# Reordered odd-block copies, low-part subtractions and one sign sum in a convolution and matrix-product kernel

**Profile.** How to read it: one execution, slowest core, us unless ns; L and a number is a source line. 1 busy time by engine, 2 the same in 40 slices (tenths; PEclk the granted TensorE clock), 3 DMA queues, 4 the chain that set the end, 5 groups by cost and what they waited for, 6 DMA issues and landing times. The chain is left out here.

```text
span 187.5 us, 2763 instructions
## 1 busy us (share of the span) xinstructions
PE 168.9 (90%) x914; PEld 140.9 (75%) x914; DVE 139.2 (74%) x180; ACT 71.4 (38%) x68; POOL 37.6 (20%) x43
## 2 busy tenths in 40 slices
PE   7599999999569999998889969998899978999892
PEld 2487889897569889986788848885898867886681
DVE  5634576969983898767996399757996699777862
ACT  4201996253840229302590328412860333105000
POOL 4220600004602150004500433013500450000000
PEclk9859999999957999999999999999999999999999
DMA  5677497876979962789628885796948650805005
GB/s 218 127 145 278 184 188 193 198 178 97 275 166 250 234 245 88 169 256 218 254 38 223 244 176 219 172 253 147 329 91 245 117 229 12 202 13 224 0 0 224
DMA packets 27485, 33.38 MB, mean 178 GB/s; under 512 B 3536, under 2 KB 19856, under 8 KB 27472
## 3 DMA queue, kind: packets, MB, share of 16 engines
q1 hardware_dynamic: 22176, 25.63, 50.4%
q10 hardware_dynamic: 4912, 6.78, 12.9%
q0 software_dynamic: 384, 0.81, 1.9%
HBM read 10.06 MB, written 8.40 MB: 98 GB/s over the span
## 5 line engine op out<-in xcount | busy, mean ns | idle before, releaser
L642 DVE SCALAR_TENSOR_TENSOR x_nat<-ps_A,scale_col,x_nat 128x512 f32<-128x512 f32 x27 | 20.2, 748 | 17.5 <-PE ps_A L822 17.1
L483 ACT CAST hi<-sums 128x1024 fp32r<-128x1024 f32 x14 | 14.7, 1049 | 38.9 <-DVE sums L621 19.8
L399 POOL TENSOR_TENSOR set<-x_blk 128x512 f32<-128x512 f32 x12 | 12.8, 1088 | 79.2 <-DMA x_blk<-x_phase 79.2
L440 ACT COPY x_phase<-x_nat 128x1032 f32<-128x1032 f32 x13 | 26.9, 2103 | 1.5 <-DMA x_nat<-x 1.5
L803 PE MATMUL ps_conv<-toeplitz,w_bytes 128*128 128x128 f32 x144 | 20.2, 304 | 5.4 <-DVE y_two L595 5.4
L803 PEld LDWEIGHTS ps_conv<-toeplitz,w_bytes 128*128 128x128 f32 x144 | 19.0, 215 | 6.3 <-DVE y_two L595 6.1
L822 PE MATMUL ps_A<-sign_T,hi 128*128 128x512 f32 x80 | 22.7, 405 | 0.9 <-DVE x_nat L642 0.9
L822 PE MATMUL ps_A<-sign_T,lo 128*128 128x512 f32 x80 | 22.0, 396 | 0.0
L399 POOL TENSOR_TENSOR w_bytes<-x_blk 128x512 f32<-128x512 f32 x12 | 16.8, 1422 | 22.3 <-DMA x_blk<-x_phase 22.3
L631 DVE TENSOR_TENSOR lo<-y_sum,hi 128x1024 fp32r<-128x1024 f32 (+1 forms) x14 | 14.6, 1044 | 7.8 <-ACT hi L483 7.8
L822 PEld LDWEIGHTS ps_A<-sign_T,hi 128*128 128x128 f32 x80 | 14.8, 192 | 4.3 <-issue 1.3
(11 more groups left out here) (108 smaller groups left out, 242.8 us busy)
## 6 DMA issues: line engine op xcount, KB each, us to landing
x_nat<-x SPq DMA_DIRECT2D x16, 512.0 KB, 4.5
out<-x_nat SPq DMA_DIRECT2D x15, 512.0 KB, 2.9
x_blk<-x_phase SPq DMA_DIRECT2D x118, 64.5 KB, 3.2
y_sum<-y_two ACTq DMA_DIRECT2D x48, 128.0 KB, 3.3
w_bytes<-w_bool SPq DMA_DIRECT2D x2, 512.0 KB, 6.7
shift<-shift_dram POOLq DMA_DIRECT2D x2, 256.0 KB, 4.8
x_blk<-x_phase ACTq DMA_DIRECT2D x6, 64.5 KB, 3.7
x_blk<-x_phase POOLq DMA_DIRECT2D x4, 64.5 KB, 3.0
```

Of the source, the lines that this page charges most:

```text
L399: nc.gpsimd.tensor_tensor(dif[r][:, e], x_blk[r][:, :, e:e + M:2], x_blk[r][:, :, e + 1:e + 1 + M:2][:, :, 0:K], ALU.subtract).then_inc(di ...
L440: nc.scalar.copy(x_phase[r][:, :, 0:M + 1], line(d, r, 0, PAD + L + PAD).rearrange("r (m q) -> r q m", q=B)).then_inc(phase_ok[r], B)
L483: nc.scalar.copy(parts(hi_all, k), group(k)).then_inc(hi_ok[k], 1)
L642: nc.vector.scalar_tensor_tensor(there, bank[b], scale2_col[:, :], there, ALU.mult, ALU.add).then_inc(summed[k], 1)
```

**Starting point.**

| what | value |
|---|---|
| median of 3 runs | 193.15 us (189.35 to 194.82) |
| profiled execution, its own time | 189.35 us |
| its span | 187.5 us |
| its mean granted TensorE clock | 0.964 of full |
| TensorE busy | 168.9 us (90%) |
| VectorE busy | 139.2 us (74%) |
| ScalarE busy | 71.4 us (38%) |
| GpSimd busy | 37.6 us (20%) |

**Reference program.**

```python
out = lax.conv_general_dilated(x, weight, window_strides=(1,), padding=[(4, 4)],
                               dimension_numbers=('NCH', 'OIH', 'NCH'), feature_group_count=4)
y = out + jnp.einsum('nd,od->no', c, c_weight)[:, :, None] + bias[None, :, None]
w = kernel.astype(x.dtype) * 2.0 - 1.0           # kernel is boolean, 1024 x 1024
result = x + scale * jnp.einsum('bsi,if->bsf', y, w)   # x is (32, 64, 1024) float32
```

**Change tried.** On ScalarE the copy of the odd blocks for the first half of a double (`odd_blocks(d + 2, 0)`, at the end of a step before the high part of A) becomes `odd_blocks(d + 1, 0)` in the next step, behind the high part of A22. The high part of A22 now precedes that of S3 and S4. On VectorE the low part of S1 and S2 goes from behind the two C11 sums to between S3 and S4. The sum that makes the sign matrix T4 goes from the end of the first double to step 1, behind both `fast_y`.

```diff
 # ScalarE
             def step(d):
+                high_part("A22", d)
+                if runs(d, 2) and d > 1:
+                    odd_blocks(d + 1, 0)
                 high_part("S34", d)
                 if runs(d, 2):
                     odd_blocks(d + 1, 1)
-                high_part("A22", d)
                 if runs(d, 4):
                     to_phases(d + 2, 0)
                     to_phases(d + 2, 1)
                 if runs(d, 2):
                     to_parity(d + 1, 0)
                     to_parity(d + 1, 1)
-                if runs(d, 4):
-                    odd_blocks(d + 2, 0)
-                if runs(d, 2):
                     high_part("A", d + 1)
                     high_part("S12", d + 1)
 # VectorE
                 plain_sum("E")
                 low_part("S12", 1)
+
+            def last_signs():
+
                 dve.wait_ge(sign_ok["B21"], KH)
                 dve.wait_ge(plain_done, len(PLAIN))
-                for u in (LOW, HIGH):
+                for u in (slice(0, KH // 2), slice(KH // 2, KH)):
                     sign_sums("T4", plain("B21", u), ALU.subtract, plain("T2", u), u)
 
             def step(d):
                 if d > 1:
                     sum_up("C21_A", d - 1)
                     combine("S3", d)
+                    low_part("S12", d)
                     combine("S4", d)
                 sum_up("C11_P2", d)
                 sum_up("C11_P1", d)
-                if d > 1:
-                    low_part("S12", d)
                 if runs(d, 2):
                     fast_y(d + 1, 0)
                 low_part("A22", d)
                 if runs(d, 2):
                     fast_y(d + 1, 1)
+                if d == 1:
+                    last_signs()
                 sum_up("C12_A", d)
                 low_part("S34", d)
```

**Predicted.** The prediction took TensorE to bound the kernel: 187.5 - 4.8 - 6.1 - 1.9 + 0.6 gave 175.3 us of span, 177 us of time; with before's median 3.8 us above its profiled execution, it expected 180 us, range 175.5 to 186.

**Outcome.** New time over old: 0.936, so faster.

The changed kernel takes 177.87 us in the median of 4 runs (176.73 to 178.03), against 191.25 us for the kernel before (189.34 to 194.82, 4 runs). The ratio is 0.936, with a 95% interval of 0.929 to 0.943. It is faster by 6.4%. The profiled execution took 177.82 us and spans 176.0 us, where the one of before spans 187.5 us.

The account below looks back on a forecast made before the run.

Parts of the forecast that it names:

- TensorE bounds the kernel.: Whole kernel: TensorE, busy for 90% of the span, sets the time and in the steps stops only where VectorE is late.
- T4, 4.8 us, for the wait behind it and the slow clock: Step 1, second convolution: a 3.54 us wait and half clock cost about 6.1 us; less 1.3 us remaining, gain 4.8 us.
- T4 behind the y operations: Step 1 after the move: T4 delays the sum freeing bank A for P7; short waits for y and bank A, 1.3 us.
- The odd blocks, 6.1 us by five waits of P1 for the C21 sum: ScalarE's copy moved: VectorE's chain starts up to 1.93 us sooner, covering five waits of P1, 6.1 us in all.
- The smaller waits for y, 1.9 us, "mostly go too": TensorE's waits for y, 5.4 less 3.5 us, come from the same lateness and mostly go: 1.9 us gained.
- The low part of S1 and S2, a cost of 0.6 us at the end: VectorE, ahead of C11: makes C11 later, hidden by a convolution except in the last step, costing 0.6 us.

**Why the prediction was right.**

**The main cause is that VectorE's chain starts sooner, because ScalarE no longer waits for the blocks ahead of the high part of A.** Moving that one copy behind the high parts, with nothing else changed, gave a ratio of 0.963 (0.955 to 0.972), about 7 us, and ScalarE's whole new order gave 0.963 (0.958 to 0.968) too. With only the copy moved the high part of A started 3.9 to 4.2 us after P6, the first product behind the convolution, in steps 2 to 5, where it had been 7.2 to 7.8 us. Moving T4 alone gave 0.982 (0.976 to 0.988), about 3.4 us, and on top of ScalarE's order about 4.0 us. Together they make 0.942, and the whole change 0.936.

Point by point:

- *The time.* Summing the waits that should go gave a span of 175.3 us; it was 176.0 us. The predicted time was 180 us in 175.5 to 186, with 0.89 for faster by over 2%; it was 177.87 us. The median of before stood 3.8 us above its profiled execution; 3 us were put on for that (3.8 would have made 181), and they were not needed: all four runs lie between 176.73 and 178.03 us. That the sum came so near is in part luck. The copy and the smaller waits were put at 8.0 us and moving the copy gained about 7, T4 was put at 4.8 us and gained 4.0 behind it, and the low part was put down as a cost of 0.6 us where it cost next to nothing and may have gained 1 us.
- *"TensorE bounds the kernel."* This premise missed, though the sum came out. TensorE was busy for 90% of the span, but it wasn't what set the pace. With 14 matmuls that nobody reads in its 3.5 us wait of step 1 the clock stayed full, TensorE came 3.1 us sooner to the next product, and the kernel took 1.003 (0.999 to 1.006) of the time before, 190.65 us. The Trainium skill, "Perfetto Trace Analysis", section "Identifying the Most-Contended Engine", says that matmul busy % is not a good measure of how close TensorE is to its roofline. No run here measures the roofline; what this case shows is that 90% busy did not make TensorE the engine that the rest waited for.
- *T4, 4.8 us, for the wait behind it and the slow clock.* Moving it alone won 3.4 us, and 4.0 us once the copy was out of the way. The reason given, a wait and a slow clock on TensorE, was right as a description of the rows: the wait fell from 3.54 to 0.41 us and the 24 matmuls from 5.49 to 2.94 us. It was wrong about what they were worth: giving the clock back alone gained nothing. What counts is that VectorE takes out the first y 3.2 us sooner, so that, with ScalarE's new order in both, the high part of A of the next step comes at 56.07 instead of 60.62 us.
- *T4 behind the y operations.* 1.3 us were put down for what remains. There were 0.41 us ahead of the convolution, and P7 started some 0.3 us late for bank A: 1.24 us after the four matmuls ahead of it, where such groups follow each other in 0.93 us.
- *The odd blocks, 6.1 us by five waits of P1 for the C21 sum.* The mechanism held in kind. The size was misread: one of the five waits, 0.94 us at 174.13 us, was not P1's wait for the C21 sum but P6's for the C11 sum in the last step, with no convolution between. That wait can't go, and it is still there after (1.1 us). Four waits, 5.2 us, could go, and with the whole change they went. The copy by itself didn't cover them: with it alone, 0.71 and 1.68 us stayed, the larger one behind 2.60 us in which VectorE stood before S1, a sum of y, as y landed late. That y could be late in the place of the blocks was not in the account.
- *The smaller waits for y, 1.9 us, "mostly go too".* Only 0.6 us went: 1.3 us remain, in three waits of 0.42 us (a fourth, of 0.41 us, is the one in step 1). The three stand in the steps in which S4 takes 1.52 us instead of 0.68 us, beside GpSimd's work on blocks; in the two steps with an S4 of 0.68 us there is none.
- *The low part of S1 and S2, a cost of 0.6 us at the end.* There was next to none: P6 of the last step waits 1.06 us, and 0.94 us before. Without this part the ratio was 0.942 (0.937 to 0.946) against 0.936 (0.929 to 0.943) with it, so it may even help a little; that isn't settled.

Before, the steps went round a ring: phase copies, block transfers, the copy of the odd blocks, the high part of A queued behind it, VectorE's sums, the next phase copies. That is the likely reason why gains in TensorE's first step vanished before. From the phase copies of step 1 on, four turns took 21.3 us each in the mean before (19.8 to 23.0), 21.5 us with the filling matmuls alone and 21.0 us with T4 alone, whatever was won ahead of them; with the copy alone moved it was 19.9 us and after the whole change 19.2 us. With ScalarE's order alone it was still 21.1 us, in a profiled execution that was the slowest of five. The ring isn't the only one: with the copy moved and the filling added, the gain still didn't come (0.963 again). A second ring, through y, its transfer and VectorE's sums, is argued from the traces, by waits for y that came in the place of those for blocks, and was not tried by itself.

**What to carry to other kernels.**

When a busy engine waits a little in each step, fill one of its waits with work that nobody reads: if the time doesn't move, something else sets the pace, here a ring of waits through several engines, and time won on the busy engine at that place is worth nothing. In an engine's fixed order, look for an instruction that waits long for something wanted only much later, here 7.4 us for blocks wanted in the next step, and see what stands behind it. Check each wait of a total by its own row before the total goes into a sum.

**What the runs showed of the hardware.**

- VectorE and GpSimd slow each other when both read SBUF. The low part of A took 2.05 us beside GpSimd's differences and 1.22 us without, a sum of 128x512 took 1.52 to 1.54 us instead of 0.68, and GpSimd's pair of differences 3.03 us instead of 2.06. VectorE's operation on PSUM and x took 0.73 to 0.75 us in either case. T4 itself fell from 3.20 to 2.35 us by going to a time in which GpSimd is idle. The Trainium skill, "SBUF — State Buffer", section "SBUF: two separate sides", calls this an exclusive lock on a shared pair of ports, taken by VectorE operations with two SBUF inputs; the traces agree in which operations are slowed.
- The faster chain met GpSimd more often: the block differences of the first half rose from 12.8 us in all before to 17.9 us after, while those of the second half fell from 16.8 to 15.2 us, and VectorE's 14 sums of y rose from 0.78 to 0.98 us each. TensorE's step after goes with it: from P6 to P6 it took 18.36 us where both S1 and S4 ran at 0.68 us, 18.68 us where S1 took 1.53 us, and 19.36 and 19.37 us where both took 1.5 us.
- The granted clock fell to half (0.50 to 0.51 between 52 and 58 us) after the wait of 3.54 us, and stayed full after one of 2.64 us (with the copy moved alone), after which the 24 matmuls took 2.94 us. The length of the last wait alone doesn't decide it: with T4 moved alone the clock fell (0.59 and 0.56 in two stretches of 2 us) after a wait of 1.41 us with one of 0.38 us shortly ahead of it, and with ScalarE's order alone it stayed full after one of 1.84 us.
